# A four-layer graph network: four attribute buffers beside the first scatter, and the second filter map as two half-row products

**Profiler page.** The page is one execution under the profiler, slowest core; times in us unless marked ns, Lnnn a source line. Parts: engine busy times, 40 slices in busy tenths (PEclk is TensorE's granted clock), DMA queues, the critical chain, the costliest instruction groups (busy, mean ns, idle before and its releaser), DMA issues. The chain is left out here.

```text
span 4455.0 us, 86042 instructions
## 1 busy us (share of the span) xinstructions
PE 3779.5 (85%) x24892; PEld 2747.8 (62%) x24892; DVE 3081.8 (69%) x7137; ACT 1936.0 (43%) x6943; POOL 2573.2 (58%) x2563
## 2 busy tenths in 40 slices
PE   0588867999989999599888769999995999978886
PEld 0344437898942222488888648888885999952222
DVE  9411137777757777498888558888866777757878
ACT  0244435666620000277777336666643666640000
POOL 5777707777757777277777236666635777730000
PEclk9976668999999999699999969999997999999998
DMA  1244446666367776155555313333333222269996
GB/s 51 89 149 150 158 145 193 213 208 210 104 155 232 240 233 214 45 153 146 144 144 141 38 47 81 78 78 79 78 45 90 69 69 69 70 104 214 221 218 158
DMA packets 378155, 593.02 MB, mean 133 GB/s; under 512 B 142600, under 2 KB 308162, under 8 KB 365586
## 3 DMA queue, kind: packets, MB, share of 16 engines
q1 hardware_dynamic: 259746, 386.41, 31.3%
q0 software_dynamic: 115760, 204.34, 19.1%
q10 hardware_dynamic: 2496, 0.39, 0.0%
HBM read 394.31 MB, written 196.58 MB: 133 GB/s over the span
## 5 line engine op out<-in xcount | busy, mean ns | idle before, releaser
L938 PE MATMUL psa<-oh,msg 128*128 128x128 f32 x8800 | 1050.6, 279 | 177.4 <-ACT msg L845 127.5
L1358 POOL DMA_INDIRECT rowb<-h_rows,recb x880 | 893.7, 1016 | 476.0 <-issue 222.2
L938 PEld LDWEIGHTS psa<-oh,msg 128*128 128x128 f32 x8800 | 1012.9, 193 | 210.9 <-issue 136.2
L1486 PEld LDWEIGHTS psa<-oh,cm 128*128 128x128 f32 x7920 | 945.5, 194 | 173.2 <-issue 97.3
L1486 PE MATMUL psa<-oh,cm 128*128 128x128 f32 x7920 | 972.0, 279 | 89.4 <-ACT cm L1387 60.4
L1387 ACT ACTIVATE cm<-cm,recb 128x160 f32<-128x160 f32 (+1 forms) x2640 | 819.1, 390 | 188.2 <-DVE cm L1426 180.9
L800 POOL DMA_INDIRECT rowb<-in_x,recs x440 | 444.7, 1011 | 237.3 <-issue 118.8
L800 POOL DMA_INDIRECT rowb<-h_rows,recs x440 | 422.4, 960 | 155.5 <-issue 132.8
L281 POOL DMA_INDIRECT rec_s<-small_rec_s,pos_s x391 | 389.3, 996 | 131.0 <-issue 131.0
L452 POOL DMA_INDIRECT rec_d<-stage,pos_d x391 | 375.3, 960 | 153.5 <-issue 124.0
L883 DVE TENSOR_TENSOR msg<-rowb,recs 128x384 f32<-128x384 f32 x440 | 245.0, 557 | 259.7 <-DMA rowb<-h_rows,recs 150.7
(11 more groups left out here) (272 smaller groups left out, 4850.4 us busy)
## 6 DMA issues: line engine op xcount, KB each, us to landing
rec_d<-empty_d SPq DMA_DIRECT2D x88, 735.0 KB
rec_lin<-rowsb SPq DMA_DIRECT2D x39, 1470.0 KB
stage<-rec_lin SPq DMA_DIRECT2D x55, 1029.0 KB
recb<-rec_d SPq DMA_DIRECT2D x220, 230.0 KB
xsb<-x_turned SPq DMA_DIRECT2D x140, 336.0 KB, 11.9
xsb<-x_turned SPq DMA_DIRECT2D x224, 168.0 KB, 11.2
recb<-rec_d SPq DMA_DIRECT2D x220, 70.0 KB
rowb<-h_rows,recb POOLq DMA_INDIRECT x880
```

The source lines that it names most:

```text
L938: last = nc.tensor.matmul(b[:, q * P:(q + 1) * P], m[:, k, q * P:(q + 1) * P], o[:, k, :], start=(k == 0), stop=(k == TPG - 1), skip_group ...
L1358: pool.indirect_dma_start(rowb[slot][:, k, :], None, h_dram, bass.IndirectOffsetOnAxis(recb[slot][:, k, IDX:IDX + 1].bitcast(U32), 0)).the ...
L1486: last = nc.tensor.matmul(b[:, q * P:(q + 1) * P], m[:, k, MB + q * P:MB + (q + 1) * P], o[:, k, :], start=(k == 0), stop=(k == TPG - 1), ...
```

**Old kernel.**

- time, median of 3: 4465.08 us
- the profiled execution's own time: 4456.76 us
- its span: 4455.0 us
- TensorE busy: 3779.5 us (85%)
- VectorE, ScalarE, GpSimd busy: 3081.8, 1936.0, 2573.2 us
- mean granted TensorE clock: 0.924

**Computes.**

```python
# layer 1: filter of each edge from its 64 attributes
hid = silu(edge_scalars @ fc_w1 / sqrt(64));  w = hid @ fc_w2 / sqrt(64)      # (E,64) -> (E,64) -> (E,224)
# layer 2: filter of each edge from its 16 attributes
h = silu(edge_scalars @ (Wfc1 / sqrt(16)));   w = h @ (Wfc2 / sqrt(64))       # (E,16) -> (E,64) -> (E,192)
w0, w1, w2, w3 = split(w, [64, 128, 160], axis=-1)
e0, e1 = f0[edge_src], f1[edge_src]                                           # gathered node features
mid0 = w0 * e0 * sh0;  mid1 = w3 * einsum("eum,em->eu", e1, sh1) / sqrt(3)
mid2 = w1[:, :, None] * e0[:, :, None] * sh1[:, None, :];  mid3 = w2[:, :, None] * e1 * sh0[:, :, None]
# the four are averaged over the edges of each destination node and mapped
```

**Patch.** In `rows_in_order` the attribute tiles get four buffers for two, with a semaphore each; three parts are loaded ahead, and the load of part i+3 is issued before the store of part i. In the second filter layer the block-diagonal map `fc2` (128 x 384) becomes two maps of 64 rows x 192 columns, one below the other; each group has two products of 64 rows, each into a PSUM bank of its own, for one of 128 rows. `filtered` counts them singly. Cut to its core:

```diff
-            W, FIVE = 10, 5
+            W, FIVE, AHEAD = 10, 5, 4
...
-            e64b = [sb(sc, f"e64b{h}", [P, W, 64]) for h in range(2)]
-            e16b = [sb(sc, f"e16b{h}", [P, W, 16]) for h in range(2)]
+            e64b = [sb(sc, f"e64b{h}", [P, W, 64]) for h in range(AHEAD)]
+            e16b = [sb(sc, f"e16b{h}", [P, W, 16]) for h in range(AHEAD)]
...
-            attr_in = [sem(f"attr_in{h}") for h in range(2)]
+            attr_in = [sem(f"attr_in{h}") for h in range(AHEAD)]
...
                 def load(i):
-                    wait(sp, turned, pairs_to[i - 1] if i >= 2 else 0)
+                    wait(sp, turned, pairs_to[i - AHEAD + 1] if i >= AHEAD else 0)
...
-                for i in range(2):
+                for i in range(AHEAD - 1):
                     load(i)
                 for i, (c0, w) in enumerate(parts):
+                    if i + AHEAD - 1 < n_parts:
+                        load(i + AHEAD - 1)
                     sp.wait_ge(scaled_placed, TPG * pairs_to[i + 1])
                     sp.wait_ge(small_placed, i + 1)
...
-                    if i + 2 < n_parts:
-                        load(i + 2)
...
-                fc2 = None if one_l else sb(layer, f"fc2_{n}", [P, TPG * 192])
+                fc2 = None if one_l else sb(layer, f"fc2_{n}", [P, 192])
...
-                        psw = [ps(sc, f"psw{i}_{n}", [P, 512]) for i in range(2)]
+                        psw = [ps(sc, f"psw{i}_{n}", [P, TPG, 512]) for i in range(2)]
...
-                                wait(act, filtered, g - 1)
+                                wait(act, filtered, (g - 1) * TPG)
...
-                                    dve.wait_ge(filtered, g + 1)
-                                    w = psw[slot % 2][:, 0:TPG * 192].rearrange("p (k c) -> p k c", k=TPG)
+                                    dve.wait_ge(filtered, (g + 1) * TPG)
+                                    w = psw[slot % 2][:, :, 0:192]
...
-                                nc.tensor.matmul(psw[slot % 2][:, 0:TPG * 192], hidT[slot % 2][:], fc2[:], start=True, stop=True).then_inc(filtered, 1)
+                                for k in range(TPG):
+                                    r = slice(64 * k, 64 * (k + 1))
+                                    nc.tensor.matmul(psw[slot % 2][:, k, 0:192], hidT[slot % 2][r, :], fc2[r, :], start=True, stop=True).then_inc(filtered, 1)
```

More of the change, by code:

```diff
@@ L326, in load @@
                         if c0 < JF:
-                            sp.dma_start(b[i % 2][:], t[name][0:P * JF, :].rearrange("(p j) w -> p j w", j=JF)[:, c0:c0 + w, :]).then_inc(attr_in[i % 2], 16)
+                            sp.dma_start(b[i % AHEAD][:], t[name][0:P * JF, :].rearrange("(p j) w -> p j w", j=JF)[:, c0:c0 + w, :]).then_inc(attr_in[i % AHEAD], 16)
                         else:
-                            sp.dma_start(b[i % 2][0:ELAST, 0, :], t[name][P * JF:E, :]).then_inc(attr_in[i % 2], 16)
-                for i in range(2):
+                            sp.dma_start(b[i % AHEAD][0:ELAST, 0, :], t[name][P * JF:E, :]).then_inc(attr_in[i % AHEAD], 16)
+                for i in range(AHEAD - 1):
                     load(i)
                 for i, (c0, w) in enumerate(parts):
+                    if i + AHEAD - 1 < n_parts:
+                        load(i + AHEAD - 1)
                     sp.wait_ge(scaled_placed, TPG * pairs_to[i + 1])
@@ L384, in turn @@
                     i, k = pairs[j]
-                    pe.wait_ge(attr_in[i % 2], 32 * (i // 2 + 1))
+                    pe.wait_ge(attr_in[i % AHEAD], 32 * (i // AHEAD + 1))
                     wait(pe, turned_out, j - 1)
-                    last = nc.tensor.transpose(psT[j % 2][:, 0:P], e64b[i % 2][:, k:k + TPG, :].rearrange("p k c -> p (k c)"), ident[:])
+                    last = nc.tensor.transpose(psT[j % 2][:, 0:P], e64b[i % AHEAD][:, k:k + TPG, :].rearrange("p k c -> p (k c)"), ident[:])
                     m = five(j)
                     if m is not None:
-                        last = nc.tensor.transpose(psT[j % 2][0:FIVE * 16, P:2 * P], e16b[i % 2][:, FIVE * m:FIVE * (m + 1), :].rearrange("p k c -> p (k c)"), ident[:])
+                        last = nc.tensor.transpose(psT[j % 2][0:FIVE * 16, P:2 * P], e16b[i % AHEAD][:, FIVE * m:FIVE * (m + 1), :].rearrange("p k c -> p (k c)"), ident[:])
                     last.then_inc(turned, 1)
@@ L1628, in build @@
                 (wv[:, NV:2 * NV], t[p2 + "Wsc1"]),
-                *((fc2[64 * k:64 * (k + 1), 192 * k + c:192 * k + c + 64], t[p2 + "Wfc2"][:, f0:f0 + 64])
+                *((fc2[64 * k:64 * (k + 1), c:c + 64], t[p2 + "Wfc2"][:, f0:f0 + 64])
                   for k in range(TPG) for c, f0 in ((0, 64), (64, 0), (128, 128)))),
```

**Outcome.** The edit saved 2.5% of the run time.

The changed kernel takes 4358.46 us, the median of four runs (4341.42 to 4378.03), for 4465.26 us of the kernel before beside it: a ratio of 0.9753, 95% interval 0.9725 to 0.9782, or 110 us less (0.0247 x 4465.26; the two medians lie 107 us apart). The profiled execution took 4359.52 us, its span is 4357.7 us. The forecast was 4335 us with a range of 4300 to 4385.

A forecast was written before the change was run, and what follows sets the result against it. It took TensorE to bound both stages, idle for attribute loads in the first scatter and always busy in the second filter loop. Sum: 4465 - 80 - 50 = 4335 us, range 4300 to 4385.

The forecast's parts named there:

- The wait for attributes: First scatter: TensorE idles for attribute loads in 37 of 39 parts, 75 us in all; nearly all of it goes.
- The clock may rise: First scatter: where gaps vanish, TensorE's granted clock, 0.60 in much of the stage, may rise; no separate size given.
- GpSimd's scatter is the floor: First scatter: GpSimd's scatter of the source records limits the stage, so at most about 95 us can be won.
- 80 us were counted: First scatter: the saving put into the forecast, 80 us; 50 or 60 if the clock stays low and some wait remains.
- The new filter products: Second filter loop: four passes on 64 rows replace two, saving 0.25 us in each of 220 groups, 55 us, taken as 50.
- The halves might run one after the other: Second filter loop: no overlap and two more weight loads a group, 33 us more; with moved waits 4498 us; slower 0.02.
- the wait might move to the stores: First scatter: earlier loads only move the wait to the stores; together with halves run in turn 4498 us; slower 0.02.
- The sum: Whole kernel: the effects of the two stages add, 4465 - 80 - 50 = 4335 us.

**Why the prediction was right, and which term of it was off.**

The change gave 110 us (ratio 0.9753, 0.9725 to 0.9782). The main cause is the first scatter: the loads of the edge attributes are asked for earlier, TensorE no longer stands idle for them, and its clock stays up. With the first part of the diff alone (four buffers, the load ahead of the store) the kernel took 0.9777 of its time before (0.9753 to 0.9801), about 96 us less, and with the half-row products alone 0.9944 (0.9920 to 0.9968), 25 us less.

*The wait for attributes (forecast: nearly all of 75 us go).* Right. TensorE waited 37 times, 75.0 us in all, and not once afterwards. The forecast laid the wait to a load that is issued only behind the 1,470 KB store of the part two before it. With two buffers and only the load moved ahead of that store the kernel took 4377.34 us, with four buffers as well 4376.66: the order alone is enough, and the number of buffers added nothing to it. A load still follows a store in the queue, 0.4 us behind it in the changed kernel and 1.9 us with two buffers. But it is the store of an earlier part, so the load lands before TensorE needs it.

*The clock may rise, and GpSimd's scatter is the floor at about 95 us; 80 us were counted.* Right in mechanism, and 11 us low: the first gather of the next stage started 91.3 us earlier. The granted clock was 0.60 to 0.69 between 250 and 550 us in the kernel before and 1.00 between 150 and 350 us after. The rows ended 208 us earlier (644.56 to 436.53), of which only 75 are the waits themselves; the other 133 come with the faster pace. TensorE's own busy time shows it: for some 1,590 instructions from 150 us to the end of the rows it was busy 418 us before and 282 after, some 135 us less for the same work. More than half of the 208 us can't be used, since GpSimd's last scatter instruction starts at 563 us in both kernels. With every second column left out of that scatter the changed kernel took 4242.51 us in one run, 116 us less again.

*The new filter products save 0.25 us a group, 55 us in all, rounded to 50.* This is the term that was mis-sized: 25 us were measured. The product itself came out near the forecast: it holds TensorE 0.53 us for 0.75, where 0.48 had been estimated by halving the time of four half-row passes of 224 columns that ran at half clock (1.05 us). At full clock those four hold it 0.58 us in the changed kernel (252.48 to 253.06), and not 0.53, so the estimate was low. It gives a saving of 0.27 us, which was taken as 0.25; 0.22 or 0.23 were measured. What failed is the silent step that the rest of the group stays as it is. The one-hot sums behind the filters grew from 1.87 to 1.98 us, because their first weight load is no longer hidden under the last filter pass. With two products over all 128 rows, each in a bank of its own as in the change, and the first scatter as before, that load was again 0.16 us ahead, the sums were back at 1.88 us, and the kernel took 0.9992 of its time before. So 0.23 - 0.11 = 0.12 us a group remain, times 220 is 26 us. The Trainium skill, in "TensorEngine Tiling (Array Packing)", section Key Properties, says that "Changing tiling mode (not just tile) drains the TensorE". The trace agrees on the way out of the half rows: the first load for 128 rows doesn't run ahead of the passes on 64, and the group loses 0.11 us. On the way in no loss is seen: from the turn's first pass to the filters' first it is 0.37 us with half rows and 0.36 with two products over all rows. The trace of before shows what was at risk, a load that runs 0.33 us ahead of its pass, which started at 3102.55:

```profile
3102.22 0.62 PEld L1486 LDWEIGHTS psa<-oh,cm 128*128 128x128 f32 x3
```

The same page of the Trainium skill, section Theoretical Speedup, gives up to 2x where the small dimension is 64 or less. Here 0.75 us became 0.53, a factor of 1.4, with two passes of 192 columns on each half.

*The halves might run one after the other and cost 33 us, and the wait might move to the stores.* The first did not happen. The second did in part: ScalarE now waits for the store of the rows, 41.3 us in 34 waits of at most 2.0, but the stage ends with GpSimd all the same.

*The sum.* Of 130 us forecast 110 were measured. That it came so near is in part luck, since the two errors have opposite signs: the scatter gave 11 to 16 us more than was counted (80) and the filter loop 25 less (50). The two parts alone add up to 121 us, within the noise of the 110. In the profiled execution 91 came from the scatter and 25 from the filter loop, while the unchanged stretches between them were slower by some 20 us. The largest piece is layer 1's loop: from its first to its last group of VectorE products it took 613.1 us before and 623.1 after. It is not shown to be an effect of the change: in five other kernels with the same layer 1 it took 609.3, 610.2, 613.2, 615.8 and 615.3 us, the last three with the faster scatter, and the last of them with both parts of the change. Why one execution takes longer there than another stays open.

**What to carry to other kernels.**

Where one queue issues both, issue a prefetch ahead of the large store, or deep enough that it lands in time behind one: moving two lines did here as much as moving them and doubling the buffers. When an engine gains in a stage, look for the engine that ends the stage next; here the rows gained 208 us and the stage 91. When a product is swapped for one on half the rows, cost its neighbour too: look in the trace for how far ahead the next weight load runs, because that is what a change of form puts on the path.

**What was not expected of the hardware.**

The waits cost more through the clock than by themselves. There was about one in each part of 12 us, 27 of them of 0.9 to 1.7 us and ten of 3.6 to 5.7. In the kernel before the window from 450 to 550 us has TensorE busy 84.10 us of 100 at a clock of 0.60; in every kernel without the waits it was at 1.00 in the windows between 150 and 350 us, busy 97 us or more of 100.

The granted clock that the profile shows was misleading at the start. The kernel before shows 1.00 from 150 to 250 us, yet every set of four half-row passes (L406) took 1.12 us there, as one did at a clock of 0.50 at 277.72 us, and not the 0.65 that most took in the faster kernel. Two kernels with the same first scatter show 0.66 in that window. So the clock was low there too, although from 155 to 262 us no wait for the attributes was longer than 1.6 us. These two rows are of TensorE's timelines, before and then after:

```profile
181.66 1.12 PE L406 MATMUL psw<-fc2a,hid 64*128 64x224 f32 x4
```

```profile
252.48 0.65 PE L406 MATMUL psw<-fc2a,hid 64*128 64x224 f32 x4
```

Here the duration of a known instruction was the surer measure of the clock.
